# Statistics taken from raw x, modulation in smaller groups, and four weight units in the first pass

### What is the reference?

```python
# x (2, 2048, 1024); per-feature attention over the 2 batch rows
mod = (silu(c) @ wmod).reshape(2, 6, 1, -1)      # sa, ca, ga, sb, cb, gb
h = layernorm(x) * (1 + ca) + sa
scores = einsum('lnc,lmc->lnm', q, q) / sqrt(C)  # q = transpose(h, (2, 0, 1)), l = feature
x = x + ga * (h + softmax(scores) @ q)           # gates ga, gb: at least 0.25 in magnitude
h = layernorm(x) * (1 + cb) + sb
x = x + gb * (W_down @ (silu(W_gate @ h) * (W_up @ h)))   # D_FF = 2752, float32
```

### What does the change do?

Squares and products are formed from raw x as soon as it has landed. The statistics enter through the stationary operand (`pick`, 4 columns wide, in place of a column of ones), with constants added behind. ScalarE squares both rows in one instruction; four squares go to GpSimd. Only own pairs become xhat. wmod comes in groups of halves and quarters of the features; the score algebra runs once for each half. `att` takes the attention result, and the gate is applied when it is added to x. The second variance comes from the sum of squares minus the squared mean. The first pass takes four units, with three of the modulation quarters between its matmuls; identity matmuls (`keep_warm`) are put into waits of TensorE; transposes of own raw rows move to one pair ahead.

```diff
-POOL_SQUARES = (2, 5, 8, 11, 14)
-CENTRED = ((0, 2), (2, 4), (4, 6), (6, 7), (7, 8))
+POOL_SQUARES = (4, 5, 7, 9)
+LATE_COEFS = 10
+NCOEF = 4
+DVE_W_LO = (0, 3)
+POOL_W_LO = (1, 2)
 HALF = 512
...
-PART_COUNTS = (4, 2, 4, 2)
+PART_COUNTS = (2, 2, 1, 1, 1, 1, 1, 1, 2)
 FIRST_PART = [sum(PART_COUNTS[:i]) for i in range(len(PART_COUNTS))]
 NPART = sum(PART_COUNTS)
-FIRST_G = FIRST_PART[3]
-GB_SLOT = 2
-AFTER_PAIR = (7, 12)
-AFTER_SUM = (5, 9, 13, 15)
+G_GA, G_B, G_GB = 2, 4, 8
+FIRST_G = FIRST_PART[G_GB]
 MAX_ROWS = max(PART_COUNTS) * NB
-GB_AFTER_UNIT = 17
-GB_TILES = (2, 9)
-GB_ROWS, GB_KEPT, GB_TURNED, GB_TAKEN = 13, 14, 15, 16
+SLOT_OF_PART = (0, 1, 2, 3, 0, 1, 2, 4, 2, 4, 2, 2)
...
+            load_part(1)
+            load_part(2)
+            sp.wait_ge(pair_summed, NPAIR)
+            for j in range(3, FIRST_PART[G_B]):
                 load_part(j)
-            sp.wait_ge(pair_summed, NPAIR)
             sp.wait_ge(cross_summed, NPAIR // 2)
-            for m in range(W_RING):
+            for m in range(EARLY):
                 if m == 2:
-                    sp.wait_ge(part_done, FIRST_G - 2)
+                    sp.wait_ge(part_done, FIRST_PART[G_GA])
                 load_w(m)
-            load_part(FIRST_G)
-            for m in range(W_RING, NUNIT):
+            load_part(FIRST_PART[G_B])
+            sp.wait_ge(att_done, KD)
+            for q in range(1, NQ):
+                load_part(FIRST_PART[G_B + q])
+            load_w(EARLY)
...
-                pool.wait_ge(xhat_0, i + 1)
-                if i in POOL_SQUARES:
-                    pool.wait_ge(pair_summed, i - 1)
-                    g.tensor_tensor(sq[NB * (i % 2)][:], xt[i % XRING][:, 0, :], xt[i % XRING][:, 0, :], ALU.mult).then_inc(sq_pool, 1)
-                pool.wait_ge(xhat_1, i + 1)
+                pool.wait_ge(x_loaded[i % XRING], 16 * (i // XRING + 1))
                 if i >= CROSS_RING:
                     pool.wait_ge(cross_summed, (i - CROSS_RING) // 2 + 1)
                 g.tensor_tensor(cross[i % CROSS_RING][:], xt[i % XRING][:, 0, :], xt[i % XRING][:, 1, :], ALU.mult).then_inc(cross_done, 1)
-            pool.wait_ge(cross_done, NPAIR)
-            for k in POOL_TILES:
-                pool.wait_ge(mixed_done, k + 1)
-                pool.wait_ge(scaled_done, k + 1)
-                g.tensor_tensor(x_f[:, k, :], x_f[:, k, :], scaled[:, k, :], ALU.add).then_inc(x2_pool, 1)
-            pool.wait_ge(whi_done, 2)
-            g.tensor_tensor(w_lo[1][:], w_raw[1][:], w_hi[1][:].bitcast(F32), ALU.subtract).then_inc(w_lo1_done, 1)
-            for k in range(KD):
-                if k in DVE_LO:
-                    continue
-                pool.wait_ge(xhi_done, k + 1)
-                g.tensor_tensor(x_lo[:, k, :], x_raw[:, k, :], x_hi[:, k, :].bitcast(F32), ALU.subtract).then_inc(xlo_pool, 1)
+                if i in POOL_SQUARES:
+                    if i >= SQ_RING:
+                        pool.wait_ge(pair_summed, i - SQ_RING + 1)
+                    g.tensor_tensor(sq[i % SQ_RING][:, 1, :], xt[i % XRING][:, 1, :], xt[i % XRING][:, 1, :], ALU.mult).then_inc(sq_pool, 1)
+            pool.wait_ge(w_done, 1)
+            for m in POOL_W_LO:
+                pool.wait_ge(whi_done, m + 1)
+                g.tensor_tensor(w_lo[m][:], w_raw[m][:], w_hi[m][:].bitcast(F32), ALU.subtract).then_inc(w_lo_pool, 1)
...
+            def squares(i):
+                act.wait_ge(x_loaded[i % XRING], 16 * (i // XRING + 1))
+                if i >= SQ_RING:
+                    act.wait_ge(pair_summed, i - SQ_RING + 1)
+                if i in POOL_SQUARES:
+                    s.activation(sq[i % SQ_RING][:, 0, :], xt[i % XRING][:, 0, :], ACT.Square).then_inc(sq_act, 1)
+                else:
+                    s.activation(sq[i % SQ_RING][:], xt[i % XRING][:], ACT.Square).then_inc(sq_act, 1)
...
-            def scales(i):
+                dve.wait_ge(mv_done, i + 1)
+            def coefs(i):
                 dve.wait_ge(std_done, i + 1)
-                if i >= 2:
-                    dve.wait_ge(xhat_0, i - 1)
-                    dve.wait_ge(xhat_1, i - 1)
-                v.reciprocal(rstd[i % 2][:], std[i % 2][:]).then_inc(rstd_done, 1)
-                dve.wait_ge(rstd_done, i + 1)
-                dve.wait_ge(mv_done, i + 1)
-                v.scalar_tensor_tensor(shift[i % 2][:], mv[i % 2][:, 1, 0:1], -1.0, rstd[i % 2][:, 1:2], ALU.mult, ALU.mult).then_inc(
-                    shift_done, 1)
-                if FIRST_OWN <= i < FIRST_OWN + OWN:
-                    dve.wait_ge(own_turned, (i - FIRST_OWN + 1) * PIECES)
-                v.tensor_scalar(xt[i % XRING][:, 0, :], xt[i % XRING][:, 0, :], mv[i % 2][:, 0, 0:1], rstd[i % 2][:, 0:1],
-                                ALU.subtract, ALU.mult).then_inc(xhat_0, 1)
+                v.reciprocal(pick[:, i, 0:NB, 0], std[:, i, :]).then_inc(inverted, 1)
+                dve.wait_ge(inverted, i + 1)
+                mean, inverse = [mv[:, i, n, 0:1] for n in range(NB)], [pick[:, i, n, 0:1] for n in range(NB)]
+                for n in range(NB):
+                    v.tensor_scalar(pick[:, i, 2 + n, 0:1], inverse[n], inverse[n], None, ALU.mult)
+                    v.tensor_scalar(pick[:, i, n, 1:2], mean[n], inverse[n], inverse[n], ALU.mult, ALU.mult)
+                    v.tensor_scalar(pick[:, i, n, 2:3], mean[1 - n], inverse[0], inverse[1], ALU.mult, ALU.mult)
+                v.tensor_scalar(pick[:, i, 4, 3:4], inverse[0], inverse[1], None, ALU.mult).then_inc(coefs_done, 1)
+                if is_own(i):
+                    for n in range(NB):
+                        ins = v.tensor_scalar(shift_own[:, i - FIRST_OWN, n:n + 1], mean[n], inverse[n], -1.0, ALU.mult, ALU.mult)
+                    ins.then_inc(own_shift, 1)
...
+                for k in range(h * KH, (h + 1) * KH):
+                    dve.wait_ge(scaled_done, k + 1)
+                    for n in range(NB):
+                        ins = v.scalar_tensor_tensor(att[:, k, batch(n)], xhat_f[:, k, batch(1 - n)], coef[:, 1, n, k:k + 1],
+                                                     att[:, k, batch(n)], ALU.mult, ALU.add)
+                    ins.then_inc(att_done, 1)
+            def residual(h):
+                for k in range(h * KH, (h + 1) * KH):
+                    for n in range(NB):
+                        ins = v.scalar_tensor_tensor(x_f[:, k, batch(n)], att[:, k, batch(n)], gate[:, 0, n, k:k + 1],
+                                                     x_f[:, k, batch(n)], ALU.mult, ALU.add)
+                    ins.then_inc(x2_done, 1)
...
+            def norm(k):
+                if k == 0:
+                    dve.wait_ge(spread_done, 1)
+                v.tensor_tensor(xd[:, k, :], ps[:, RSTD, :], x_f[:, k, :], ALU.mult).then_inc(xr_done, 1)
+                dve.wait_ge(xr_done, k + 1)
+                if k == 0:
+                    dve.wait_ge(spread_done, 2)
+                v.tensor_tensor(xd[:, k, :], ps[:, SHIFT, :], xd[:, k, :], ALU.add).then_inc(xn_done, 1)
+            def raw_part(k):
                 dve.wait_ge(xn_done, k + 1)
                 v.tensor_scalar(x_raw[:, k, batch(1)], xd[:, k, batch(1)], cb1[:, 1, k:k + 1], mod[:, 3, 1, k:k + 1],
                                 ALU.mult, ALU.add).then_inc(raw_1, 1)
-                if k == 0:
-                    xn_part(1)
-                if k - 1 in DVE_LO:
-                    x_lo_part(k - 1)
-            for m in range(2, W_RING):
+            w_lo_part(0)
+            dve.wait_ge(squares_summed, 1)
+            dve.wait_ge(mean_squared, 1)
+            v.scalar_tensor_tensor(var_f[:], ps[:, SQUARE_SUM, 0:P], 1.0 / D, square_f[:], ALU.mult, ALU.subtract).then_inc(var_raw, 1)
+            dve.wait_ge(std2_done, 1)
+            v.reciprocal(rstd_f[:], std_f[:]).then_inc(inv_done, 1)
+            dve.wait_ge(inv_done, 1)
+            v.scalar_tensor_tensor(shift_f[:], ps[:, X_SUM, 0:P], -1.0 / D, rstd_f[:], ALU.mult, ALU.mult).then_inc(shifts_done, 1)
+            norm(0)
+            w_lo_part(3)
+            for q in range(NQ):
+                take_quarter(q)
+                dve.wait_ge(mod_b_done, q + 1)
+                for k in (2 * q, 2 * q + 1):
+                    if k == 1:
+                        norm(1)
+                    raw_part(k)
+                for k in (2 * q, 2 * q + 1):
+                    x_lo_part(k)
+                    if k + 2 < KD:
+                        norm(k + 2)
...
-                streams = [xt[i % XRING][:, 0, :], xt[i % XRING][:, 1, :], sq[NB * (i % 2)][:], sq[NB * (i % 2) + 1][:]]
+                streams = [xt[i % XRING][:, 0, :], xt[i % XRING][:, 1, :], sq[i % SQ_RING][:, 0, :], sq[i % SQ_RING][:, 1, :]]
                 for h in range(NHALF):
                     for q, of in enumerate(streams):
-                        ins = mm(ps[q * QP:(q + 1) * QP, SUMS[h], :], to_row0, of[:, h * HALF:(h + 1) * HALF],
```

(254 more changed lines are left out.)

401 lines of the change are left out of this document (198 added, 203 removed).

### What did one profiled run look like?

How to read it: one execution, slowest core, us unless ns; L and a number is a source line. 1 busy time by engine, 2 the same in 40 slices (tenths; PEclk the granted TensorE clock), 3 DMA queues, 4 the chain that set the end, 5 groups by cost and what they waited for, 6 DMA issues and landing times.

```text
span 495.2 us, 5897 instructions; the slowest of 8 cores (491.3 to 495.2 us)
## 1 busy us (share of the span) xinstructions
PE 448.2 (91%) x2424; PEld 330.0 (67%) x2424; DVE 248.0 (50%) x395; ACT 179.7 (36%) x228; POOL 66.7 (13%) x45
## 2 busy tenths in 40 slices
PE   0389588978689999999999999999999999999997
PEld 0134122443468888888888878888888777788775
DVE  2899999497973456614356643343425332322100
ACT  2598777364572322214333222232424121221100
POOL 1357677142320000000000000000000000000000
PEclk9999987997899999999999999999999999999999
DMA  7999999999522222273322224323006334234000
GB/s 219 342 334 338 338 334 345 332 336 337 196 82 90 85 87 85 85 255 120 135 85 86 85 85 145 143 92 130 35 1 234 102 115 135 73 129 138 21 23 21
DMA packets 14140, 78.59 MB, mean 159 GB/s; under 512 B 1824, under 2 KB 1952, under 8 KB 10528
## 3 DMA queue, kind: packets, MB, share of 16 engines
q1 hardware_dynamic: 14112, 78.21, 46.7%
HBM read 76.10 MB, written 2.10 MB: 158 GB/s over the span
## 4 chain that ended last, share of the span: by engine, by line
PE 75%; DVE 8%; ACT 1%; issue 1%; DVEq 0%; ACTq 0%
PE ps L891 15%; PE ps L893 15%; PE ps L892 15%; PE ps L920 8%; PE ps L917 8%; PE ps L919 8%; DVE x_f L596 2%; PE ps L741 1%; PE ps L762 1%; DVE x_raw L638 1%; DVE xd L624 1%; PE ps L773 1%; DVE xd L609 1%; DVE w_lo L614 1%; DVE bn L473 1%
## 5 line engine op out<-in xcount | busy, mean ns | idle before, releaser
L891 PE MATMUL ps<-x_hi,w_hi 128*128 128x512 f32 x328 | 127.9, 390 | 0.8 <-DVE w_lo L614 0.8
L893 PE MATMUL ps<-x_hi,w_lo 128*128 128x512 f32 x328 | 127.6, 389 | 0.0
L892 PE MATMUL ps<-x_lo,w_hi 128*128 128x512 f32 x328 | 127.6, 389 | 0.0
L614 DVE TENSOR_TENSOR w_lo<-w_raw,w_hi 128x1024 fp32r<-128x1024 f32 x42 | 51.4, 1230 | 68.6 <-ACT w_hi L414 68.0
L891 PEld LDWEIGHTS ps<-x_hi,w_hi 128*128 128x128 f32 x328 | 61.6, 188 | 14.7 <-DVE w_lo L614 1.2
L892 PEld LDWEIGHTS ps<-x_lo,w_hi 128*128 128x128 f32 x328 | 61.6, 188 | 12.8
L893 PEld LDWEIGHTS ps<-x_hi,w_lo 128*128 128x128 f32 x328 | 61.6, 188 | 12.7
L920 PE MATMUL ps<-h_hi,d_lo 128*128 128x512 f32 (+1 forms) x176 | 69.3, 394 | 0.0
L917 PE MATMUL ps<-h_hi,d_hi 128*128 128x512 f32 x176 | 69.2, 393 | 0.0
L414 ACT CAST w_hi<-w_raw 128x1024 fp32r<-128x1024 f32 x43 | 45.1, 1054 | 64.0 <-DMA w_raw<-wgu 63.6
L741 PE MATMUL ps<-xt,unit 128*32 128x512 f32 x128 | 37.7, 723 | 32.4 <-ACT sq L361 32.0
(11 more groups left out here) (124 smaller groups left out, 414.5 us busy)
## 6 DMA issues: line engine op xcount, KB each, us to landing
wm<-wmod SPq DMA_DIRECT2D x12, 2048.0 KB, 18.7
w_raw<-wgu SPq DMA_DIRECT2D x42, 512.0 KB, 4.2
xt<-x SPq DMA_DIRECT2D x16, 1024.0 KB, 15.1
d_raw<-wdn SPq DMA_DIRECT2D x16, 704.0 KB, 4.8
out<-x_f SPq DMA_DIRECT2D x8, 256.0 KB, 4.3
w_raw<-wgn SPq DMA_DIRECT2D x1, 512.0 KB, 4.4
eye_t<-eye SPq DMA_DIRECT2D x1, 64.0 KB, 8.1
ct<-cT SPq DMA_DIRECT2D x1, 8.0 KB, 8.4
```

What stands on the lines that cost most here:

```text
L614: v.tensor_tensor(w_lo[m % W_RING][:], w_raw[m % W_RING][:], w_hi[m % W_RING][:].bitcast(F32), ALU.subtract).then_inc(w_done, 1)
L891: mm(bank, hi[:, w], x_hi[:, k, :], start=k == 0, stop=False)
L892: mm(bank, hi[:, w], x_lo[:, k, :], start=False, stop=False)
L893: ins = mm(bank, lo[:, w], x_hi[:, k, :], start=False, stop=k == KD - 1)
```

### What were the times without the change?

| | |
|---|---|
| time, median of 3 | 499.3 us (498.79 to 500.35) |
| span of the profiled execution, slowest core | 495.2 us (all cores 491.3 to 495.2) |
| TensorE busy | 448.2 us (91%) |
| VectorE busy | 248.0 us (50%) |
| ScalarE busy | 179.7 us (36%) |
| GpSimd busy | 66.7 us (13%) |
| DMA | 78.59 MB, mean 159 GB/s |

### What did the forecast say?

TensorE was taken to bound the kernel from its first gate/up matmul on, behind a chain of VectorE, ScalarE and small matmuls. Terms -8 + 1.5 + 3.2 + 0.5 = -2.8 us gave 496.5 us, range 488 to 510.

### What happened to the run time?

Slower: a run takes 2.6% more time than it did.

The changed kernel took 513.7 us (median of 6, 511.9 to 514.0) against 499.25 us (6 runs of before): ratio 1.0261, 95% interval 1.0235 to 1.0288. It is slower, by about 13 us.

A forecast was written before the change was run, and what follows sets the result against it.

The forecast's parts named there:

- All three terms of the sum: Pass over x -8 us, work up to the first gate/up matmul +1.5, first pass over the units +3.2 and 0.5.
- the pass over x: Start to products: squares and products of raw x made ahead, with a shorter VectorE loop, save 8 us together.
- the chain up to the first gate/up matmul: Between products and first gate/up matmul: score algebra twice, two operations for one, no mean subtraction; plus 1.5 us.
- the first pass over the weight units: First gate/up matmul to third tile: net plus 3.2 us for added modulation and turning, and 0.5 for a wait.
- VectorE's loop: In the pass over x: replacing the xhat write saves about 3 us over 16 pairs.
- seven tiny operations: Per pair in VectorE's loop: estimated 0.6 us, in place of the 0.80 us write of xhat.
- The tail behind the loop: Last statistics to modulation: 10.5 us falls to 5.5, with 1.3 of coefficients, two rounds of sums, one modulation.
- Modulation in the first pass: Three modulations and turnings, 7.6 us, move in; four units fill 4 us and more of the old pass; net plus 3.2.
- the wait at the first tile behind the pass: After the first pass over the units: a wait costing 0.5 us.
- The rival named in the forecast: VectorE's loop: GpSimd products delay tiny operations 2 us every two pairs; 15 us longer, about 511 us; chance of slower 0.38.

### Why was the prediction wrong?

**Direction and size.** Forecast was a gain of 2.8 us, a time of 496.5; measured was a loss of about 12 to 14 us. All three terms of the sum were off, and all to the same side: the pass over x gave 4.7 us instead of 8, the chain up to the first gate/up matmul cost 8.6 instead of 1.5, and the first pass over the weight units 7.7 instead of 3.7.

**The pass over x: direction right, too large.** Statistics from raw x were to save 8 us; as a mean of the cores the stage ended 4.7 us earlier. Of this VectorE's loop gave 1.9 us (last statistics at 74.9 us after 76.8), where 3 were forecast because seven tiny operations were to take less time, 0.6 us, than the write of xhat that they replace, 0.80 us. They take more, 1.2 us: a pair that nothing held up took 3.80 us before (from 66.13 to 69.93 us on core 7) and takes 4.04 now. What the loop gained came from the other side, that a tiny operation is no longer held up by GpSimd, which had stretched about every third pair, often to 5.05 us. So the sign of this step was partly luck. The tail behind the loop shrank from 10.5 to 7.7 us where 5.5 was forecast: the sums could start only 1.5 us behind the last statistics, and sums and products took 4.5 us beside the modulation's 1.7.

**The chain up to the first gate/up matmul: mis-sized, +1.5 forecast, +8.6 measured, the largest miss.** Between core 7 before and core 2 after, the slowest cores, it grew by 9 us. From the first operation of the score algebra to the finished x took 21.1 us before (94.5 to 115.6) and 29.8 us after (88.05 to 117.9). The algebra runs twice, 4.4 and 4.7 us. The two passes of multiply-adds cost 7.1 and 6.5 us of VectorE, plus 3.8 us of waiting for ScalarE; the old single pass took 12.6. The sums over the finished x took 2 us less than before, as the subtraction of the mean is gone (to 122.6 us, 4.7 behind it, after 6.7). Then two spreads, a modulation, a copy and a turning in a row brought the first matmul to 133.05: 10.5 us behind the sums, where it was 8.0 (122.3 to 130.3). The forecast had named only operations of VectorE and had no term for its waits or for TensorE's own list. With all identity matmuls left out the stage got 3.0 us shorter (47.1 for 50.1 us) and the ratio fell from 1.0261 to 1.0152. So they account for about a third of the 8.6 us. The rest is read from the trace and was not isolated by a run.

**Modulation in the first pass: this is the largest single cost that the runs isolate.** The forecast was plus 3.2: 7.6 us of new work, of which 4.4 were to fill time that the old pass lost. That is the step that failed. The old pass took 15.0 us where 48 matmuls need 10.9, but TensorE was idle for only 1.6 of these 4.1 us (busy 13.42); the other 2.5 us were matmuls that ran longer, at a granted clock of 0.54 over the first 3.7 us. The work put in between did not win that back: the new pass has 0.66 over its first 5 us. The new work took 9.3 us, 6.9 for three modulations (3.2, 1.9 and 1.9, the first at the lower clock) and 2.4 for three turnings. Together with 0.5 us for the wait at the first tile behind the pass, which came as forecast, 9.3 less 1.6 of idle time is 8.2, against 7.7 measured. With the modulations and turnings of the pass cut to a remnant, the stage took 27.5 us for 33.6, the time 502.65 us for 509.1, and the ratio fell from 1.0244 to 1.0106. That is over half of the loss. Before the change this modulation stood ahead of the pass, where TensorE had room beside VectorE's work (7.6 us busy of the 10 from 115 to 125 us).

**The rival named in the forecast did not happen.** GpSimd's products running freely were to hold up VectorE's tiny operations and cost 15 us. The tiny operations took 0.2 to 0.3 us beside a running product. The time came out near the rival's, for another reason.

The main cause of the slower time, then: TensorE work was moved into a stretch that TensorE bounds (27.5 us without it, 33.6 with it). The second is a longer chain ahead of that stretch (50 us for 41.5). Together they outweighed the 4.7 us gained in the pass over x. What stays open is how the 5.6 us of the chain that are left without identities divide between the doubled algebra, the separate gate, the order of TensorE's list and the loads of wmod, which are issued late: without identities TensorE waited up to 5.5 us for them. Partly open is also why the ratio without identities fell by 1.1%, 5 us, where the profiled stage got 3.0 us shorter; about 2 us lie in the two later stages, which took 1.4 and 0.7 us more than before in the first profile of the change and 0.4 and 0.1 in a second one.

### What carries over to other kernels?

Ask of each operation moved which engine bounds the stretch it goes to. Only idle time inside such a stretch can take up work, here 1.6 us: compare the busy time with the length of the stretch, because a stretch that is longer than its matmuls need may be slow for its clock and not idle. Filler matmuls that keep a clock up stand in the same queue as real ones: count them on the chain, here 3.0 us. When an operation is split into halves so that a later stage may start early, check that the stage can use the early half; here the second statistics need all of x, and the algebra, run twice, took 4.4 and 4.7 us.

### What did the runs show of the hardware?

A tiny VectorE operation with one tensor in memory and per-partition scalars was not held up by GpSimd (0.26 us beside a product of 2.36 us), while one with two tensors waited 1.88 us for a product of 1.90 us in the trace before. The Trainium skill's page "SBUF — State Buffer", section "SBUF: two separate sides", says that the port pair shared by the two engines is an exclusive lock, which VectorE takes in a two-port mode, or for two inputs in SBUF against a GpSimd instruction that reads SBUF. Both traces agree with it, 0.26 and 1.88 us.

With the identity matmuls taken out of TensorE's waits its granted clock was lower, 0.50 (1.2 GHz) against 0.90 in the same ten us of the same core. A modulation took 3.64 us at 0.50 and 1.90 us at 1.00 (2.4 GHz), and keeping the clock up was still a loss: the kernel was 1.1% faster without.

Matmuls of 32 columns each into four quarters of the partitions ran side by side. Eight of 512 columns took 1.85 us, one alone 0.97 us. The Trainium skill's page "TensorEngine Tiling (Array Packing)", section "Theoretical Speedup", gives up to four times for such columns. By the runs here eight took 1.9 times as long as one, close to the two times that four at a time would give. With the stationary operand 4 columns wide in place of 32, the 16 records of a pair's sums still took 1.7 us.
